# One loop of TensorE's program written out: 32 chunks of a recurrence in a two-layer transformer block

## The chip, the core and the metric

The kernel runs on one core of a Trainium2 chip. The metric is the time on the device in microseconds (us) of one execution. The core's five engines each run a program of their own: TensorE (PE: matrix products, and PEld for its weight loads), VectorE (DVE), ScalarE (ACT), GpSimd (POOL) and SyncE (SP), which here issues the DMAs. They meet at semaphores only.

## The reference

Two layers work on `x` of 16 sequences, 512 tokens and 256 channels. Each layer is an attention-like part and a feed-forward part, each behind a layer norm whose shift, scale and gate come from a condition. The first part of the first layer is a recurrence over chunks of 16 tokens, with 16 heads of 16 channels and a state of two 4 x 16 matrices for each head:

```python
def step(carry, xs):                      # 32 chunks of 16 tokens
    W_in, W_out = carry
    q_t, k_t, v_t, lr_t = xs
    k_h = softmax(einsum('blhd,bDhd->blhD', k_t, W_in)) * lr_t[..., 1:]
    q_h = softmax(einsum('blhd,bDhd->blhD', q_t, W_in))
    qk = einsum('bqhD,bkhD->bhqk', q_h, k_h) * mask
    o_t = einsum('bqhD,bDhd->bqhd', q_h, W_out) + einsum('bhqk,bkhd->bqhd', qk, v_t)
    W_out = W_out + einsum('bnhD,bnhd->bDhd', k_h, v_t)
    for _ in range(2):
        g_out = -attn(W_in, k_t, v_t)
        g_in = -attn(W_out, v_t, k_t)
        W_in = W_in - lr_in * g_in
        W_out = W_out - lr_out * g_out
    return ((W_in, W_out), o_t)
```

Ahead of it stand projections, a short convolution and a normalisation, and behind it the output projection, a low-rank feed-forward part, and the second layer with windowed attention.

## The kernel before

The kernel has three stages, one after the other. The first makes q, k, v, gate and rates for each of the 16 sequences. The second is the recurrence, from about 477 to about 1210 us of the span. The third does the rest in eight pairs of sequences. Every engine has its program written by hand, with loops (`Fori`) that the engine itself runs, and waits on the semaphores of the other engines.

The recurrence has 32 chunks. All heads and sequences are done at once, in tiles that are small for TensorE. Each engine loops over 4 rounds (`ROUNDS`) of 8 chunks (`CPR`), and inside a round its eight chunks are written out. So each engine jumps back to the top of its own loop three times: PE at line 869, ACT at 1310, POOL at 1585, DVE at 1871 (SP's loop covers the two inner rounds, with the outer ones written out). The number of the chunk, and with it the values that semaphores are compared with, depends on the round, so that inside a loop they are worked out in registers.

One chunk on PE, in program order, counted in matmuls as the profile counts them (a product in float32 is two of them, a transpose one; each comes with a weight load of its own):

- `scores` (line 834) of k and q, named a0, and of the earlier state, named a1: 64 and 64 small matmuls, without anything between them;
- transposes L884 (2) and L887, `sums` (L846, 2), a transpose L893, `add_state` (L854, 16);
- `updates` (L841) three times, 64 matmuls each: p1v, p2v and khv;
- transposes L861 (4), L911 and L913, `sums` (2);
- `scores` against the out state, b0 and b1: 64 and 64;
- transpose L925, `add_state` (8), transpose L928, `updates` pb0 (64), `add_state` (8), `updates` pb1 (64);
- transpose L937, `sums` (2), transpose L942, `sums` (2).

That is 630 matmuls and 630 weight loads in a chunk. The other engines work between these: ACT copies a0 out of PSUM (L1326), takes exponents, and spreads the transposed weights into block form (L1292, four instructions at a time), DVE does maxima, sums, products and the other half of the spreads (L1852), and POOL the running sums and outputs (L1609, L1570, L1558). ACT begins a round with a load of its activation table (L1311). The last thing that ACT does in a chunk is the spread of the new in state, for which a0 of the next chunk waits.

Of the kernel before, what the change touches and what calls it, by code (L numbers as in the profile page):

```python
# [20 lines left out]
ROUNDS = CHUNKS // CPR  # L21
# [51 lines left out]
def adaln_two_layers(nc, x, w_in, taps, w_out, ln_g, ln_b, w_in_init, w_out_init, u1, v1, b1, u2, v2, b2,  # L73
                     cond, wmod, w_attn, w_proj, w_r, w_k, w_v, mu, ident_c, blocks_c, parity_c, mask_c, four_c, scan_c, out):
    ctx = ExitStack()
    with ctx:
# [632 lines left out]
        def _(pe):  # L709
# [134 lines left out]
            def sums(j):  # L844

                return pe.matmul(bank[RUN_BANKS[j]][:], causal, kv[:, j], start=True, stop=False, skip_group_check=True)  # L846
# [19 lines left out]
            pe.wait_ge(st_pool.sem, st_pool.at(0, "no_kv"))  # L866
            sums(1)
            sums(0)
            with pe.Fori(0, ROUNDS) as n:
                dve, pool, act, mine = re_dve, re_pool, re_act, re_pe  # L870
                for i in range(CPR):
                    c = n * CPR + i
# [1367 lines left out]
```

## Time and profile before

| | us |
|---|---|
| median of 3 runs | 2533.22 (2533.12 to 2538.01) |
| the profiled execution's own time | 2533.14 |
| its span, first to last instruction | 2531.3 |
| the recurrence's 32 chunks within it | 481.0 to 1208.3 |

In that execution PE is busy for 86% of the span, DVE for 63%, ACT for 62% and POOL for 43%. In the profile an idle stretch of an engine stands with what ended it. [...]

### The profile page before, as it was taken

To read this page: it belongs to the slowest core of one execution; us is meant where nothing else is said; L and a number is where in the kernel's file an instruction comes from. 1 tells how busy PE (TensorE), PEld (TensorE's weight loads), DVE (VectorE), ACT (ScalarE), POOL (GpSimd) and SP (SyncE) were. 2 spreads that over 40 slices of the span, in tenths; PEclk is the share of its full clock that TensorE was granted. 3 is DMA by queue.
4 is the path that set the end of the run, shared out by engine and by line. 5 is a ranking of instruction groups with operands and counts; after the bars stand their busy time and mean duration, and the time that the engine had idled before them with its cause. 6 is when DMAs were issued, how large, how long until landed. Compare 5 with 4: busy or idle time off the path is not lost.

```text
span 2531.3 us, 88431 instructions
## 1 busy us (share of the span) xinstructions
PE 2166.9 (86%) x32563; PEld 1390.6 (55%) x32563; DVE 1596.6 (63%) x3896; ACT 1576.2 (62%) x4079; POOL 1086.6 (43%) x1204
## 2 busy tenths in 40 slices
PE   5999997487788787787389999999999999999898
PEld 4554454255555555455246566575664756647466
DVE  1888886477666666667247477474764747647465
ACT  2788787377676666667248466484654846547464
POOL 0122122377677677667524423344233442334323
PEclk8999999699788888889699999999999999999999
DMA  4455555623233233231421231312213122130120
GB/s 150 126 158 164 162 156 160 119 68 85 66 79 74 68 85 76 56 72 39 137 52 31 71 75 43 94 32 66 67 48 94 42 58 60 52 89 4 39 50 18
DMA packets 403135, 201.57 MB, mean 80 GB/s; under 512 B 273776, under 2 KB 389104, under 8 KB 402688
## 3 DMA queue, kind: packets, MB, share of 16 engines
q1 hardware_dynamic: 402688, 195.65, 29.6%
q8 instruction: 276, 4.52, 0.8%
q14 instruction: 171, 1.40, 0.2%
HBM read 101.67 MB, written 69.27 MB: 68 GB/s over the span
## 4 chain that ended last, share of the span: by engine, by line
PE 55%; ACT 15%; issue 12%; DVE 12%; POOL 3%; DMA 1%; SPq 1%; ACTq 0%; DVEq 0%; POOLq 0%
PE psum L982 11%; PE psum L763 6%; ACT arena L1492 6%; ACT arena L1292 5%; PE psum L1075 4%; DVE arena L1785 4%; PE psum L834 3%; PE psum L846 3%; PE psum L1034 3%; PE psum L841 3%; PE psum L1042 3%; PE psum L1111 3%; PE psum L1148 2%; PE psum L1098 2%; PE psum L1129 2%
## 5 line engine op out<-in xcount | busy, mean ns | idle before, releaser
L1716 POOL TENSOR_TENSOR arena<-arena 128x400 f32<-128x400 f32 x256 | 218.3, 853 | 482.8 <-DVE arena L2132 482.8
L1292 ACT ACTIVATE arena<-psum,scan_sb 64x128 f32<-64x128 f32 x1152 | 308.3, 361 | 106.0 <-PE psum L911 88.4
L1492 ACT ACTIVATE arena<-psum,arena 128x100 f32<-128x100 f32 x1024 | 269.5, 365 | 6.0 <-DVE arena L2124 5.9
L1785 DVE SCALAR_TENSOR_TENSOR arena<-psum,taps_sb,arena 128x511 f32<-128x511 f32 (+2 forms) x288 | 213.8, 747 | 60.7 <-ACT arena L1201 53.9
L1534 POOL TENSOR_TENSOR arena<-arena 128x512 f32<-128x512 f32 x64 | 79.4, 1274 | 359.0 <-ACT arena L1227 359.0
L763 PE MATMUL psum<-arena,w_in_sb 128*128 128x512 f32 x512 | 230.0, 598 | 0.9 <-issue 0.9
L841 PE MATMUL psum<-arena 128*32 128x17 f32 x10240 | 134.9, 191 | 98.3 <-issue 65.1
L1852 DVE TENSOR_TENSOR arena<-psum,scan_sb 64x512 f32<-64x512 f32 x290 | 189.0, 673 | 7.6 <-PE psum L942 7.6
L846 PE MATMUL psum<-arena,scan_sb 128*128 128x512 f32 x264 | 186.5, 799 | 1.9 <-DVE arena L1852 1.9
L841 PEld LDWEIGHTS psum<-arena 128*32 128x32 f32 x10240 | 115.5, 117 | 123.1 <-issue 71.7
L2124 DVE TENSOR_REDUCE arena<-psum 128x4 f32<-128x400 f32 x256 | 146.4, 573 | 57.1 <-PE psum L1098 46.7
L1484 ACT ACTIVATE arena<-psum 100x512 f32<-100x512 f32 x256 | 155.7, 608 | 41.9 <-PE psum L1111 35.7
L1609 POOL TENSOR_TENSOR arena<-arena 128x512 f32<-128x512 f32 x128 | 133.6, 1065 | 93.5 <-ACT arena L1346 88.7
L1111 PE MATMUL psum<-ident,arena 128*100 128x128 f32 x1024 | 162.8, 282 | 4.5 <-ACT arena L1484 0.5
L2128 DVE TENSOR_REDUCE arena<-arena 128x4 f32<-128x400 f32 x256 | 145.6, 569 | 19.7 <-ACT arena L1492 13.6
L763 PEld LDWEIGHTS psum<-arena,w_in_sb 128*128 128x128 f32 x512 | 95.8, 192 | 110.6 <-issue 110.1
L1098 PE MATMUL psum<-arena 64*128 64x100 f32 x2048 | 156.1, 273 | 0.0
L834 PEld LDWEIGHTS psum<-arena 128*32 128x32 f32 x8192 | 89.2, 119 | 106.5 <-ACT arena L1292 77.1
L1558 POOL TENSOR_TENSOR arena<-arena 128x512 f32<-128x512 f32 x132 | 139.6, 1058 | 0.1
L1098 PEld LDWEIGHTS psum<-arena 64*128 64x128 f32 x2048 | 137.2, 190 | 0.0
L834 PE MATMUL psum<-arena 128*32 128x16 f32 (+1 forms) x8192 | 99.1, 195 | 30.1 <-issue 18.9
L1111 PEld LDWEIGHTS psum<-ident,arena 128*100 128x100 f32 x1024 | 102.9, 128 | 35.1 <-ACT arena L1484 12.9
(220 smaller groups left out, 4712.2 us busy)
## 6 DMA issues: line engine op xcount, KB each, us to landing
arena<-arena SPq DMA_DIRECT2D x144, 128.0 KB
arena<-x SPq DMA_DIRECT2D x32, 512.0 KB, 3.9
arena<-gates_d SPq DMA_DIRECT2D x112, 128.0 KB, 4.0
v_rows_d<-arena SPq DMA_DIRECT2D x64, 136.0 KB
k_rows_d<-arena SPq DMA_DIRECT2D x64, 136.0 KB
arena<-k_rows_d SPq DMA_DIRECT2D x128, 68.0 KB, 2.0
arena<-v_rows_d SPq DMA_DIRECT2D x128, 68.0 KB, 2.2
v_d<-arena SPq DMA_DIRECT2D x32, 256.0 KB, 4.3
```

The lines of the kernel that those rows point to most:

```text
L763: mm = pe.matmul(bank[2 + j % 6][:], w_in_sb[:, k, j * P:(j + 1) * P], a_h[:, k], start=(k == 0), stop=(k == KT - 1))
L834: mm = pe.matmul(dst[j * NST:(j + 1) * NST, x], by_tile(st)[:, j, x], tok[:, j, x], start=True, stop=True)
L841: mm = pe.matmul(dst[j * NST:(j + 1) * NST, x], by_tile(pb)[:, j, x], rows[:, j * PP + x], start=True, stop=True)
L846: return pe.matmul(bank[RUN_BANKS[j]][:], causal, kv[:, j], start=True, stop=False, skip_group_check=True)
L982: mm = pe.matmul(B(s, banks[a])[:, j * DIM:(j + 1) * DIM], lhs(k, 2 * a + j), rhs(k), start=(k == 0), stop=(k == KT - 1))
L1098: mm = pe.matmul(B(s, top)[:, k * KEYS:(k + 1) * KEYS], c_qb[s][rows, k, f], c_k[s][rows, k, f], start=False, stop=True, skip_group_check= ...
L1111: mm = pe.transpose(bank[TURNED][0:KEYS, tok(u)], c_soft[s][:, f % 2, u], ident[:])
L1292: ins = act.activation(dst.rearrange("p (t x a) -> p t x a", x=PP, a=INNER)[upper, :, x], src.rearrange("p (t a) -> p t a", a=INNER)[upper ...
L1492: act.activation(c_soft[s][:, f % 2, u], sc, ACT.Exp, bias=c_max[s][:, u:u + 1]).then_inc(c_act.mark(f"exp{s}{f}u{u}"), 1)
L1716: pool.tensor_tensor(soft, soft, c_rec[s].unsqueeze(2).broadcast_to([P, 4, KEYS]), ALU.mult).then_inc(c_pool.mark(f"prob{s}{f}"), 1)
L1785: ins = dve.scalar_tensor_tensor(out=a_acc[:, t, j:TOK], in0=bank[2 + t][:, 0:TOK - j], scalar=taps_sb[:, t % KT, col:col + 1], in1=a_acc[ ...
L1852: return dve.tensor_tensor(dst.rearrange("p (t x a) -> p t x a", x=PP, a=INNER)[rows, :, xs], src.rearrange("p (t a) -> p t a", a=INNER)[r ...
```

## The change

The loop over rounds in PE's program becomes a loop of the language in which the kernel is written, so that all 32 chunks stand in PE's program, and the chunk's number is known when the program is made. The operations, their order and what each waits for stay the same. The programs of the other four engines are the same as before, with their loops.

```diff
@@ -866,7 +866,7 @@
             pe.wait_ge(st_pool.sem, st_pool.at(0, "no_kv"))
             sums(1)
             sums(0)
-            with pe.Fori(0, ROUNDS) as n:
+            for n in range(ROUNDS):
                 dve, pool, act, mine = re_dve, re_pool, re_act, re_pe
                 for i in range(CPR):
                     c = n * CPR + i
```

On PE, from the last `sums` ahead of the recurrence to the first `updates` of its first chunk, before:

```order
L846 MATMUL psum<-arena,scan_sb 128x512
L869 UNCONDITIONAL_BRANCH
L869 ISA
L878 ISA [waits blk_loaded0]
L879 ISA [waits re_dve]
L834 MATMUL psum<-arena 32x32 [waits re_act]
L834 MATMUL psum<-arena 32x32 x31
L834 MATMUL psum<-arena 32x16 x32
L883 ISA
L884 MATMUL psum<-ident,arena 128x128 [waits re_act]
L883 REGISTER_ALU
L884 MATMUL psum<-ident,arena 128x128 [waits re_act]
```

and the same place now:

```order
L846 MATMUL psum<-arena,scan_sb 128x512
L834 MATMUL psum<-arena 32x32 [waits re_act,re_dve,blk_loaded0]
L834 MATMUL psum<-arena 32x32 x31
L834 MATMUL psum<-arena 32x16 x32
L884 MATMUL psum<-ident,arena 128x128 [waits re_act] x2
```

The jump into the loop is gone, and so are the instructions that work out a value to compare with. A matmul that waits for several semaphores has a wait-only instruction ahead of it, which this listing leaves out; it shows all the waits at the matmul.

On PE in the first chunk, from the start of khv to the transpose of the out state (L911), before:

```order
L841 MATMUL psum<-arena 32x17 [waits re_act]
L841 MATMUL psum<-arena 32x17 x31
L907 ISA
L908 REGISTER_ALU [waits re_pool]
L861 MATMUL psum<-ident,arena 128x128 [waits re_act]
L861 MATMUL psum<-ident,arena 128x128 x3
L910 REGISTER_ALU
L911 MATMUL psum<-ident,arena 128x128 [waits re_dve]
```

and now:

```order
L841 MATMUL psum<-arena 32x17 [waits re_act,re_dve]
L841 MATMUL psum<-arena 32x17 x31
L861 MATMUL psum<-ident,arena 128x128 [waits re_act,re_pool]
L861 MATMUL psum<-ident,arena 128x128 x3
L911 MATMUL psum<-ident,arena 128x128 [waits re_dve]
```

The matmuls stand in the same order, and two register instructions and an ISA instruction between them are gone. It is so at every wait of the chunk: each `scores` and `updates` had two register instructions ahead of it. In the program as built, the eight chunks of the loop body were 10,376 instructions with the weight loads, 1297 to a chunk: 1260 of matmuls and weight loads, and 37 for registers, waits and the loop. Now a chunk has 1273, of which 13 are wait-only. PE's whole program grows from 17,047 to 47,405 instructions of 64 bytes; what one execution runs through stays nearly the same, since the loop ran its body four times.

## Rows read from the trace of the kernel before

**Rows 1.** The page: span, PE's instructions, and a DMA queue (packets, MB, share)

```profile
span 2531.3 us, 88431 instructions
PE 2166.9 (86%) x32563; PEld 1390.6 (55%) x32563; DVE 1596.6 (63%) x3896; ACT 1576.2 (62%) x4079; POOL 1086.6 (43%) x1204
q8 instruction: 276, 4.52, 0.8%
```

**Rows 2.** Waits of PE, 477 to 1208 us: us in total, times, longest

```profile
PE psum L841 <- issue: 65.1, 40, 2.5
...
PE psum L834 <- issue: 18.9, 20, 2.9
...
PE psum L834 <- DVE arena L1865: 3.4, 1, 3.4
```

**Rows 3.** Timeline of PE behind the first jump: start, us, what, count, [idle before]

```profile
658.36 1.27 PE L834 MATMUL psum<-arena 128*32 128x32 f32 x80 [2.46 <-issue]
661.50 0.84 PE L834 MATMUL psum<-arena 128*32 128x16 f32 x48 [1.88 <-issue]
662.28 0.69 PE L884 MATMUL psum<-ident,arena 128*128 128x128 f32 x2
...
670.79 0.31 PE L841 MATMUL psum<-arena 128*32 128x17 f32 x13 [2.32 <-issue]
```

**Rows 4.** Busy time (x matmuls) by stretch: PE, PEld, DVE, ACT, POOL, clock, DMA

```profile
661.50:670.79 9.29, 6.73 (x250) 4.74 (x250) 5.54 (x18) 5.03 (x17) 3.57 (x4) 0.81 0.46 104
```

**Rows 5.** Timeline of PE in the round's second chunk: the same columns

```profile
694.31 0.37 PE L841 MATMUL psum<-arena 128*32 128x17 f32 x21 [1.81 <-issue]
...
699.58 0.46 PE L834 MATMUL psum<-arena 128*32 128x16 f32 x34 [0.62 <-issue]
```

**Rows 6.** Sequencers of PE and ACT at the jumps: ns min/median/max, first and last start

```profile
L869 PEldq COMPARE_BRANCH  x4: 83/3568/4014, 654.4 to 1207.3; - x4
...
L1310 ACTq COMPARE_BRANCH  x4: 40/45/45, 655.2 to 1207.4; - x4
```

**Rows 7.** Timeline of all engines around the first jump, 653 to 658.5 us

```profile
655.08 1.13 ACT L1292 ACTIVATE arena<-psum,scan_sb 64x128 f32<-64x128 f32 x4 [0.64 <-PE psum L942]
...
658.42 0.69 DVE L1865 TENSOR_REDUCE arena<-arena 128x32 f32<-128x512 f32 x1 [2.66 <-POOL arena L1558]
658.43 1.28 ACT L1311 ACT_TABLE_LOAD   x1 [2.22 <-issue]
```

**Rows 8.** Timeline of ACT behind the three jumps

```profile
659.72 0.45 ACT L1326 ACTIVATE arena<-psum 128x128 f32<-128x128 f32 x2
...
844.59 0.45 ACT L1326 ACTIVATE arena<-psum 128x128 f32<-128x128 f32 x2
...
1026.16 1.28 ACT L1311 ACT_TABLE_LOAD   x1 [1.85 <-issue]
```

**Rows 9.** Timeline of PE behind the second and third jump

```profile
843.55 0.88 PE L834 MATMUL psum<-arena 128*32 128x32 f32 x80 [2.87 <-issue]
846.70 0.84 PE L834 MATMUL psum<-arena 128*32 128x16 f32 x48 [2.27 <-issue]
847.47 0.69 PE L884 MATMUL psum<-ident,arena 128*128 128x128 f32 x2
...
1030.51 0.84 PE L834 MATMUL psum<-arena 128*32 128x16 f32 x48 [1.75 <-issue]
1031.28 0.69 PE L884 MATMUL psum<-ident,arena 128*128 128x128 f32 x2
```

**Rows 10.** PE's sequencer ahead of b1: two register instructions, first and last start

```profile
L921 PEldq ALU_OP  x32: 32/32/32, 493.7 to 1200.6; - x32
...
L922 PEldq ALU_OP  x32: 32/32/32, 493.8 to 1200.7; - x32
```

**Rows 11.** Timeline of PE in the first chunk of the first round

```profile
495.05 0.40 PE L834 MATMUL psum<-arena 128*32 128x16 f32 x26 [0.49 <-issue]
...
501.20 0.84 PE L841 MATMUL psum<-arena 128*32 128x17 f32 x47 [0.94 <-issue]
```

## What I predict, and how

> **What bounds the kernel now.** The change touches PE's program in the recurrence, 727 of the 2531 us of the span, so I read only that stretch closely: first the waits of PE there, then the timeline of PE alone, then the other engines around the moments at which a loop starts again. PE had no shortage of work: in 40 plus 20 places it stood still for "issue" [rows 2], which means that no semaphore held it and its instructions had not come. These stalls sum to 65.1 + 18.9 = 84.0 us, and a 61st one, of 3.42 us at the third jump, is booked on DVE because another wait happened to end last. The chain of work of a chunk runs through PE (a0 and a1, transposes, updates, sums) and back through ACT and DVE, with no second path beside it, so a stall of PE here is time of the kernel unless a wait for ACT follows at once.
>
> **What the stalls are.** The queue that fetches PE's instructions moved 4.52 MB in 276 transfers [rows 1], 16.4 KB each. PE ran 2 x 32563 = 65,126 matmuls and weight loads; with some 2,800 instructions of its sequencer that is 246 to a transfer, so one transfer is 256 instructions of 64 bytes, the last ones partly used. The spacing bears it out: between the stalls that end at 661.50 and 670.79 [rows 3] lie 250 matmuls [rows 4], 500 instructions with the weight loads and about 12 of the sequencer, which is 2 x 256. So PE stands at borders of 256 instructions when it reaches one before the next block has arrived. From border to border at least 3.14 us pass (658.36 to 661.50, [rows 3]), in the updates 3.6 to 4.2. Work that takes longer than that hides the fetch; 128 small matmuls in a row take 1.3 to 1.9 us and don't.
>
> There are two kinds of these stalls. At each of the three jumps back PE's sequencer sits in the branch for 3.6 to 4.0 us [rows 6], PE idles 2.46, 2.87 and 3.42 us, and stands a second time 80 matmuls later, 1.88, 2.27 and 1.75 us [rows 3, 9]: the second block is asked for only when the first has come. Together 8.75 + 5.90 = 14.65 us. The remaining 84.0 - 11.23 = 72.8 us (the five of the six that are booked on issue taken off) fall inside straight code, 2.3 us to a chunk, most of it as one stall in khv: 2.32 and 1.81 us [rows 3, 5], with one of 0.62 in b1 [rows 5].
>
> **Term 1: the three jumps.** The simple sum would give back all 14.65 us. But the other engines keep their loops and jump at the same moment. ACT's branch is at 655.2 [rows 6] and takes 45 ns, yet ACT's next instruction, the table load, starts at 658.43, and DVE's first at 658.42 [rows 7], both 3.2 us behind their jumps, although ACT had finished its spreads at 656.21. They are refetching as well. Without PE's jump a0 can start at about 656.3, but the copy of a0 (L1326) still waits for ACT, and only then can L884 turn it. So what PE can gain is the time between the end of ACT's copies and L884: 662.28 - (659.72 + 0.45) = 2.11; 847.47 - (844.59 + 0.45) = 2.43; in the third, where the table load ends at 1026.16 + 1.28 = 1027.44 and the copies could follow, 1031.28 - 1027.89 = 3.39 [rows 3, 8, 9]. Sum 7.9 us. The bounds are 0 (DVE or ACT come later still) and 14.65. I take 7.9.
>
> **Term 2: the register instructions.** A chunk loses 33 register and similar instructions and 4 others, and gets 13 wait-only ones. One follows the other by 0.1 us (493.7 and 493.8, [rows 10]). If all 24 fewer were on the path, it would be 2.4 us a chunk, 77 us in all, but nearly all run while PE is still busy or waits for ACT. They show only where PE has its own work behind it and no one to wait for: between b0 and b1, and behind khv. Two places of 0.1 us, of which I count 0.06 each, 32 times: 4.0 us. Bounds 0 and 2 x 0.1 x 32 = 6.4. The matmuls, their order and all other engines' programs cost what they did.
>
> **Term 3: where the borders fall.** This is the part that the diff doesn't show. In the loop a chunk has 1297 instructions, five blocks and 17, so each chunk's borders lie some 8 matmuls earlier than the last one's (13 matmuls of khv left behind the stall in the first chunk, 21 in the second, [rows 3, 5]), and each round begins anew. Now a chunk has 1273, five blocks less 7: the borders move 3.5 matmuls later in each chunk and never start again. Counted in the built program, they lie at matmuls 82, 209, 336, 462 and 589 of the first chunk (336 is in khv, with 6 left). From chunk 19 on they pass over the places that they have in the loop today, and I expect today's 2.3 us there. In chunks 1 to 18 the places are new.
> - In chunks 5 to 12 the border leaves khv and falls into b0, behind two slow `sums` and a wait. The khv stall goes (2.0 us, between the two rows), but the stretch from pb0 to the end of pb1 shortens to about 2.9 us of work for a fetch of 3.1 to 4.2, and a stall of about 1.1 comes there. Net -0.9 us, 8 times: -7.2 us. Bounds: 0, and -2.0 x 10 if chunks 3 to 12 lose the khv stall and nothing comes.
> - A block is asked for late if PE meets a long wait soon after a border. In the first chunk 26 matmuls are left at the border of 495.05, then PE waits, and it stands again at 501.20 for 0.94 us though 6.15 us have passed [rows 11]. In two of the four rounds it was so. Now 18 borders have at most 27 matmuls ahead of a wait (b1's end in chunks 0 to 4, pb1's end in 4 to 11, a1's end in 9 to 13): 18 x 0.94 / 2 = +8.5 us. Bounds: 0, and 18 x 1.9 = 34 if each is as long as a stall in khv.
>
> Term 3 together: +1.3 us.
>
> [...]
>
> **The sum.** From the profiled execution's own 2533.1 us (2531.3 of span and 1.8 around it; the median of the runs is 2533.2, the same): 2533.1 - 7.9 - 4.0 + 1.3 = 2522.5, say 2523 us. PE's later loop over pairs of sequences also sits at other borders now, but its matmuls are long, and I count nothing for it.
>
> **The rivals.**
> - *The new borders are free.* In chunks 3 to 12 no stall follows the khv one that goes, and blocks are never late: -20 instead of +1.3, 2533.1 - 7.9 - 4.0 - 20 = 2501 us. For it: in these chunks each border lies near `sums` of 1 to 2 us. Against it: the stretches of a chunk together have 20 us of work for five fetches of 3.1 to 4.2, so little is left for luck.
> - *Late blocks make it slower.* Each of the 18 borders before a wait costs 1.9 us, a full fetch behind the wait: +34.2 - 7.2 - 7.9 - 4.0 = +15.1, 2548 us. It decides from a mean of 1.06 us over these 18 on, where the sum crosses zero. For it: the request at 495.05 came late. Against it: in two of four rounds the same place cost nothing.
> - *The jump was covered.* ACT and DVE, which jump at 655.2 too, stand in for all of PE's stall, and the register instructions were hidden: terms 1 and 2 are zero, 2534.4 us, no change.
>
> **How the numbers follow.** 0.2% is 5 us, about what a measurement of this kernel can tell from no change. Forecast (2523, with 2514 to 2532 for its own spread) 0.45; free borders 0.13; covered jump 0.20; late blocks 0.22. The forecast's spread crosses 2528, so 0.37 of it counts as faster and 0.08 as the same. Faster: 0.37 + 0.13 = 0.50; same 0.08 + 0.20 = 0.28; slower 0.22. The range leaves out the far part of the free borders and of the late blocks, some 0.1 each: 2506 to 2544 us.
>
> **What the profile after would show.** Term 1: no branch at line 869, a0 of chunks 8, 16 and 24 right behind ACT's spreads, then PE idle until ACT's table load and copies are done, with ACT's gap of some 2 us as before. Term 2: b1 right behind b0, and none of the ALU rows of lines 921 and 922. Term 3: issue stalls at L841 and L834 at other places, fewer in khv in chunks 5 to 12, some at pb1's end and in a1, and a total of issue waits between 65 and 85 us; over 95 us says late blocks, under 60 free borders. What would make it wrong above all is the size of a stall at a place where today's loop never has a border, since every price of term 3 is carried over from other places.

## The result, and the profile after

The changed kernel is slower. Its median is 2579.9 us (2575.8 to 2588.6, 4 runs) against 2534.1 us (2533.1 to 2538.0, 4 runs) for the kernel before: a ratio of 1.0182, 95% interval 1.0154 to 1.0211. That is 46 us more, where 10 us less was forecast, and outside the range. The profiled execution of it, the slowest of its four, took 2588.6 us, 55.5 more than the one of before, and its page begins so:

```profile
span 2586.8 us, 87666 instructions
...
PE 2199.7 (85%) x32563; PEld 1414.2 (55%) x32563; DVE 1598.7 (62%) x3896; ACT 1576.9 (61%) x4079; POOL 1087.3 (42%) x1204
...
q8 instruction: 263, 4.31, 0.7%
```

PE ran the same 32563 matmuls as before [rows 1] but was busy 33 us longer with them, and 13 blocks of instructions fewer were fetched. Next, each group of 8 chunks of the recurrence as a window, of the kernel after and then of before (start:end, length, busy time of each engine, granted clock of TensorE, share of the DMA engines, GB/s):

```profile
480.70:696.80 216.10, 160.65 (x5041) 108.21 (x5040) 122.74 (x359) 121.63 (x408) 127.78 (x151) 0.76 0.26 58
696.80:891.00 194.20, 151.79 (x5045) 101.95 (x5045) 123.00 (x360) 122.76 (x409) 125.88 (x149) 0.80 0.31 71
891.00:1075.50 184.50, 148.56 (x5040) 99.28 (x5041) 122.40 (x360) 122.87 (x409) 128.25 (x153) 0.82 0.33 74
1075.50:1265.80 190.30, 152.41 (x5042) 102.86 (x5042) 122.60 (x361) 122.61 (x409) 129.36 (x155) 0.79 0.23 52
```

```profile
481.00:658.40 177.40, 140.02 (x5045) 94.32 (x5046) 121.25 (x359) 121.09 (x408) 127.62 (x151) 0.90 0.31 71
658.40:843.60 185.20, 147.93 (x5045) 97.47 (x5048) 122.04 (x360) 123.11 (x410) 127.77 (x152) 0.84 0.33 74
843.60:1027.50 183.90, 143.29 (x5041) 97.57 (x5042) 122.87 (x361) 123.45 (x410) 128.64 (x153) 0.87 0.33 75
1027.50:1208.30 180.80, 145.76 (x5042) 96.54 (x5042) 121.53 (x360) 121.17 (x408) 125.12 (x149) 0.86 0.24 55
```

The loss is all in the recurrence: 785.1 against 727.3 us, 57.8 more, of which 38.7 lie in the first eight chunks and 9.5 in the last eight. PE was busy 613.4 instead of 577.0 us, so 36.4 of the 57.8 are the same matmuls at a lower granted clock, and 21.4 are idle time. The busy times of DVE and ACT are the same within 1.5 us a window, those of POOL within 4.3.

The waits of PE in the recurrence after (engine, line, what ended the wait: us in total, times, the longest; "issue" stands where the profile shows nothing that PE waited for):

```profile
PE psum L841 <- issue: 47.5, 33, 2.7
PE psum L834 <- issue: 46.0, 24, 2.7
...
PE psum L854 <- issue: 3.5, 3, 1.3
```

With one of 1.2 us at L861, shown in the timeline below, and one of 0.2 at L846 that is 98.4 us for issue, with no jump among them, against 87.4 with the three jumps [rows 2]. In straight code it was 72.8. Stalls moved from khv (in L841, 65.1 before) to a0, a1, b0 and b1 (L834, 18.9 before). Chunk 3 of the kernel after, which took 28.2 us, on PE's timeline (start, length, engine and operation, count, idle time before it and what ended it):

```profile
565.47 0.97 PE L834 MATMUL psum<-arena 128*32 128x32 f32 x92
569.02 0.50 PE L834 MATMUL psum<-arena 128*32 128x16 f32 x36 [2.57 <-issue]
...
569.84 1.02 PE L846 MATMUL psum<-arena,scan_sb 128*128 128x512 f32 x2
...
577.28 0.27 PE L861 MATMUL psum<-ident,arena 128*128 128x128 f32 x1 [1.22 <-issue]
...
582.62 0.30 PE L834 MATMUL psum<-arena 128*32 128x16 f32 x6 [1.96 <-issue]
...
589.18 0.56 PE L841 MATMUL psum<-arena 128*32 128x17 f32 x25 [1.07 <-issue]
...
589.93 1.92 PE L846 MATMUL psum<-arena,scan_sb 128*128 128x512 f32 x2
```

The stalls stand at matmuls 92, 345, 472 and 599, where the prediction had counted the borders (92, 346, 472, 599 after 3 shifts of 3.5). So the places were right. But four of five borders stall, for 6.8 us in all. The rows of L846 show the second part of the loss: at 569.84 two `sums` took 1.02 us, with a granted clock of 1.00 in that stretch, and at 589.93, behind the stalls, 1.92 us, with one of 0.50.

**When blocks are asked for.** The trace has the start of each instruction fetch, a transfer of 16,384 bytes in queue q8. Every wait of PE for issue in the recurrence, 60 before and 62 after, ended 2.2 to 3.0 us behind the start of such a transfer, which itself took 0.9 to 1.7 us: PE stood there for a block that had not come. In the kernel after, 28 of 159 started more than 2.7 us behind the matmul that crossed the border, in the kernel before 5 of 160; the others mostly 0.8 to 1.6 us behind it. The 28 are the borders at 306 to 346 (of chunks 0 to 3 and 28 to 31), at 462 to 476 and at 589 to 627, and three others. Each of these groups has a wait for another engine within 44 matmuls behind the border (b0's at 350, pb0's at 488, the next a0's at 630). A wait close behind is not enough, though: the borders at a1's end (109 to 127, with L884's wait at 128) and those ahead of khv's wait (258 to 275, wait at 278) were asked for after 1.1 to 1.8 us. What sets those waits apart is not shown. From this came the theory that I tested: *a border that lies closely ahead of a wait has its next block asked for only when the wait is over; the stall comes at the border after it, and the clock falls behind the stall.* The rivals were that the written-out program costs more wherever its borders lie, and that the instructions taken away from the waits, not the borders, make the difference.

### The profile page after: what moved, and what is told of

It reads as the page before. It is cut to its first block, busy times and chain, and to the rows that moved or that the text cites. A ratio compares the mean times of both kernels' runs of the same rounds, so it can differ in the third digit from the quotient of the medians.

```text
span 2586.8 us, 87666 instructions
## 1 busy us (share of the span) xinstructions
PE 2199.7 (85%) x32563; PEld 1414.2 (55%) x32563; DVE 1598.7 (62%) x3896; ACT 1576.9 (61%) x4079; POOL 1087.3 (42%) x1204
## 4 chain that ended last, share of the span: by engine, by line
PE 58%; DVE 13%; issue 12%; ACT 11%; POOL 2%; DMA 1%; SPq 1%; DVEq 1%; ACTq 0%; POOLq 0%
PE psum L982 11%; PE psum L763 6%; ACT arena L1492 5%; PE psum L846 4%; PE psum L1075 4%; DVE arena L1785 4%; PE psum L841 4%; PE psum L834 3%; PE psum L1034 3%; PE psum L1042 3%; PE psum L1111 3%; ACT arena L1292 2%; PE psum L854 2%; PE psum L1148 2%; PE psum L1098 2%
## 5 line engine op out<-in xcount | busy, mean ns | idle before, releaser
L1292 ACT ACTIVATE arena<-psum,scan_sb 64x128 f32<-64x128 f32 x1152 | 310.3, 361 | 118.2 <-PE psum L911 72.8
L841 PE MATMUL psum<-arena 128*32 128x17 f32 x10240 | 142.7, 198 | 76.7 <-issue 47.5
L846 PE MATMUL psum<-arena,scan_sb 128*128 128x512 f32 x264 | 194.8, 834 | 2.1 <-DVE arena L1852 1.9
L841 PEld LDWEIGHTS psum<-arena 128*32 128x32 f32 x10240 | 127.1, 128 | 97.4 <-issue 50.0
L834 PEld LDWEIGHTS psum<-arena 128*32 128x32 f32 x8192 | 92.0, 120 | 134.9 <-issue 63.8
L834 PE MATMUL psum<-arena 128*32 128x16 f32 (+1 forms) x8192 | 102.0, 196 | 56.8 <-issue 46.0
```

What stands on the lines that cost most here:

```text
L834: mm = pe.matmul(dst[j * NST:(j + 1) * NST, x], by_tile(st)[:, j, x], tok[:, j, x], start=True, stop=True)
L841: mm = pe.matmul(dst[j * NST:(j + 1) * NST, x], by_tile(pb)[:, j, x], rows[:, j * PP + x], start=True, stop=True)
L1292: ins = act.activation(dst.rearrange("p (t x a) -> p t x a", x=PP, a=INNER)[upper, :, x], src.rearrange("p (t a) -> p t a", a=INNER)[upper ...
```

## Experiments

All but e11 use idle instructions: PE increments a semaphore that nobody waits for. With 7 in each chunk a chunk has 1280 instructions, 5 x 256, and its borders stay in one place through all 32 chunks. A number of them ahead of the recurrence, where PE waits for the end of the first stage, sets the place. Where one profile is compared with another, "recurrence" is the time from a0 of chunk 0 to the last `sums` of chunk 31. The kernel before ran beside them in 2546.1 us (e1 to e4), 2529.7 (e5 to e8) and 2542.5 (e9 to e11), and eleven times on one chip between 2528.1 and 2545.7 us, so single totals are good to some 0.7% (17 us) only.

### Borders held in one place

```diff
 (kernel after)
+            for _ in range(96):          # e1; none in e2
+                hold(pe)
             phase_a_done(pe)
...
                     sums(0)
+                    for _ in range(7):
+                        hold(pe)
```

> The changed kernel with 7 idle instructions on PE's sequencer at each chunk's end (an increment of a semaphore that nobody waits for) and 96 ahead of the recurrence, where PE waits anyway. A chunk is then 1280 instructions, 5 x 256, and the borders stay at matmuls 34, 161, 288, 414 and 541 of all 32 chunks, as in chunk 23 of the changed kernel (21.1 us). If the place of the borders decides: 21 to 22 us a chunk, the recurrence 690 us, the whole 2490 to 2500 us. If the written-out program is slow wherever its borders fall: 24.5 us a chunk as its mean over the 32, the whole about 2590 us.

> The same with the 7 idle instructions a chunk and none ahead, so that the borders stay at matmuls 82, 209, 336, 462 and 589 of all chunks, as in chunk 0 of the changed kernel (chunks 0 to 4: 26.8 to 30.2 us). If the place decides: 28 us a chunk, the recurrence 890 us, the whole about 2695 us. If written-out code has one price wherever its borders fall: about 2590 us, and the same as e1_fixed_34.

Measured: e1 2517.0 us (recurrence 710.8), e2 2661.2 us (859.0). Two programs that differ in 96 idle instructions, run once, are 144 us apart; leaving out chunks 0, 8, 16 and 24, a chunk took 22.0 us in the mean in e1 and 26.7 in e2. So written-out code has no price of its own, and the place decides. Both sizes were off: e1 was expected at 2490 to 2500, e2 at 2695. Windows over the recurrence of e1 and of e2:

```profile
480.70:1191.40 710.70, 566.90 (x20163) 385.25 (x20162) 487.04 (x1440) 488.90 (x1634) 509.47 (x603) 0.87 0.31 70
```

```profile
480.30:1339.30 859.00, 649.34 (x20163) 436.33 (x20162) 490.71 (x1440) 492.17 (x1636) 513.42 (x608) 0.75 0.25 58
```

Of the 148 us, 82 are PE's busy time at the lower clock (0.75 against 0.87). In e2 a chunk looks like this:

```profile
614.07 0.59 PE L834 MATMUL psum<-arena 128*32 128x16 f32 x47 [0.48 <-issue]
...
622.77 0.30 PE L841 MATMUL psum<-arena 128*32 128x17 f32 x7 [2.10 <-issue]
...
629.18 0.42 PE L834 MATMUL psum<-arena 128*32 128x16 f32 x17 [1.93 <-issue]
...
635.55 0.72 PE L841 MATMUL psum<-arena 128*32 128x17 f32 x36 [0.87 <-issue]
```

In e2 the fetches behind 336, 462 and 589 started more than 2.7 us behind the border in each of the 32 chunks, 96 of 160; in e1 only 3 did. In e1 one stall of this size is left in a chunk, in khv, as in every version with its borders held:

```profile
892.91 0.95 PE L843 MATMUL psum<-arena 128*32 128x17 f32 x55 [2.06 <-issue]
```

### The loop with its borders moved, and the written-out program with its instructions back

```diff
 (e3, kernel before)
+            for _ in range(176):
+                hold(pe)
             phase_a_done(pe)
 (e4, kernel after: one ahead of each group of waits, 24 a chunk)
+                    hold(pe)
                     pe.wait_ge(dve.sem, dve.at(c, "xk"))
                     pe.wait_ge(act.sem, act.at(c, "xk"))
```

> The kernel before, its loop kept, with 176 idle instructions on PE's sequencer ahead of the recurrence, so that each round's borders fall from matmuls 120, 242, 365, 490, 617 in its first chunk to 62, 186, 312, 435, 560 in its last. These are places in which chunks 0 to 7 of the changed kernel took 24.4 to 30.2 us, where this loop now takes 21 to 22. If the place alone decides: 4 to 5 us more in each of some 24 chunks, the whole 2630 to 2660 us. If the register instructions of the loop keep the requests early wherever the borders fall: within 20 us of the kernel before, 2515 to 2555 us.

> The changed kernel with one idle instruction of PE's sequencer put back ahead of each wait where the loop has a register instruction (24 a chunk). Chunks 0 to 7 then have their borders within 1 matmul of the loop's first round, and as many instructions between them. If what was lost is the place of the borders and the instructions at the waits: chunks 0 to 7 take 175 to 182 us as in the loop (177.4) and not 216 as in the changed kernel, and the whole is 2515 to 2550 us. If written-out code is slower by itself: 200 us or more for these eight chunks, the whole 2580 or more.

Measured: e3 2583.6 us, 37.5 more than the kernel before beside it. The loop is no protection; with other borders it is as slow as the changed kernel. It fell between my two expectations: the place decides, at some 1.2 us a chunk over all 32, not the 3 to 4 expected. e4 took 2581.9 us. Its first eight chunks, with borders and instruction counts of the loop, took 185.8 us, against 177.4 in the loop and 216.1 in the changed kernel; that is most of the way back (I expected 175 to 182). The whole missed its 2515 to 2550, because I had not thought the place through: without a jump that starts the borders anew, they go on by 8.5 matmuls a chunk and reach bad places in chunks 9 to 16 and 25 to 31. These chunks took 22.6 to 28.1 us, and 32 fetches of e4 started over 2.7 us late. So the jump that the change took away did one useful thing: it set the borders back to 80 each time, and eight chunks took them only to 22. I call that chance; nothing in the code asks for it.

### The distance from a border to the next wait

```diff
 (e5: 52 ahead, 7 at the chunk's end; e6: the 7 between khv and b0; e9: 4 of them there, 3 at the end)
+                    hold(pe)             # e6: twice here
                     pe.wait_ge(pool.sem, pool.at(c, "on"))
                     pe.wait_ge(act.sem, act.before(c, "oev"))
                     turn_out().then_inc(mine.mark("ot"), 1)
+                    hold(pe)
                     pe.wait_ge(dve.sem, dve.at(c, "wok"))
...
+                    hold(pe)             # e6: twice here
                     pe.wait_ge(dve.sem, dve.at(c, "xo"))
```

> As e1_fixed_34, but with 52 idle instructions ahead of the recurrence, so that the borders stay at matmuls 56, 183, 310, 436 and 563. Chunks 28 to 30 of the changed kernel, with borders at 52 to 59, took 24.5 to 25.0 us, while the loop took 20.3 to 22.9 us with its borders at 47 to 55. If a border wants some 90 instructions between itself and the next wait (310 has 80 up to b0's wait at 350), the next block is asked for only when b0 runs and b1 stalls for about 2 us: 24.5 us a chunk, the whole about 2590 us. If only the place within the chunk counts and 34 to 56 is all good: 22 us a chunk, 2515 us.

> The same with the 7 idle instructions of a chunk not at its end but between khv and b0 (2 ahead of the wait of L861, 1 each ahead of those of L911, L913 and sums, 2 ahead of b0's), so that 87 instead of 80 instructions lie between border 310 and b0's wait. The 4th border moves from 436 to 432, the 5th from 563 to 560. If the distance to the wait decides, the block is asked for ahead of b0 and the stall in b1 shrinks from about 2 to under 1 us: 21.5 to 22.5 us a chunk, the whole 2500 to 2530 us. If the distance plays no part: the same as e5_fixed_56 within 10 us.

> As e6_fixed_56_mid, with only 4 of the 7 idle instructions between khv and b0 (3 at the chunk's end): 84 instructions between border 310 and b0's wait, 80 in e5_fixed_56 (2606 us) and 87 in e6_fixed_56_mid (2524 us). If the request goes out at a fixed distance behind the border: the result is like one of the two, within 15 us of 2606 or of 2524, and tells on which side of 84 the distance lies. If the cost falls evenly with the instructions added: about half way, 2560 us.

Measured: e5 2606.4 us (recurrence 804.7), e6 2523.7 (719.4), e9 2536.4 (729.0). With the same instructions in number, 7 idle ones moved within the chunk are worth 83 us. This is the test that decides for the distance; the last two borders of a chunk move by 3 or 4 matmuls as well, but their blocks were late once in 64 times in e5 and never in e6. In e5 the fetch behind border 310 started 3.7 us behind it (the median of 32 chunks), in e9 2.3, in e6 2.1, and in kernels with that border at 288 or 300 1.2 us. All 32 of e5 started behind b0's first matmul (by 0.1 to 1.0 us), all 32 of e6 ahead of it (by 0.3 to 1.7). So between 80 and 84 instructions the cost falls off steeply; whether the rest of it is a step or a slope stays open, since e9 and e6 lie closer together than the scatter of single runs. One chunk of each, e5 first, shows b0, b1 and the stall that goes:

```profile
893.55 0.45 PE L843 MATMUL psum<-arena 128*32 128x17 f32 x33 [1.11 <-issue]
...
896.10 0.74 PE L836 MATMUL psum<-arena 128*32 128x16 f32 x64 [0.16 <-DVE arena L1856]
897.07 0.37 PE L836 MATMUL psum<-arena 128*32 128x16 f32 x21 [0.24 <-ACT arena L1296]
899.82 0.70 PE L836 MATMUL psum<-arena 128*32 128x16 f32 x43 [2.38 <-issue]
```

```profile
894.10 0.45 PE L843 MATMUL psum<-arena 128*32 128x17 f32 x33 [1.88 <-issue]
...
897.38 1.90 PE L836 MATMUL psum<-arena 128*32 128x16 f32 x128
```

The queue of instruction blocks in e5 shows no transfer from 893.6 to 897.0; from 897.0 to 899.8 it shows this one, which starts at 897.03, 0.9 us behind the start of b0:

```profile
q8 instruction: 1, 0.02, 2.8%
```

In e6 there is none from 894.1 to 896.0, and from 896.0 to 897.4, ahead of b0, this:

```profile
q8 instruction: 1, 0.02, 4.3%
```

The windows of the two recurrences give the price of 32 late blocks at this place (e5, then e6):

```profile
481.20:1285.90 804.70, 630.99 (x20163) 424.26 (x20162) 490.31 (x1440) 491.40 (x1636) 512.45 (x606) 0.77 0.27 62
```

```profile
483.10:1202.50 719.40, 570.58 (x20163) 382.52 (x20162) 488.17 (x1440) 489.70 (x1636) 511.65 (x606) 0.87 0.30 69
```

85.3 us for 32 is 2.7 us each: 0.8 of idle time and 1.9 of the same matmuls at a lower clock. It is no constant: e2 has 93 more late blocks than e1 for 148 us, 1.6 each, since the stalls behind them differ by place (in the chunk shown above 1.93 us behind 336, 0.87 behind 462 and 0.48 behind 589).

### A good place, and the other engines' jumps

```diff
 (e7: 72 ahead, 7 at the chunk's end; e8: 72 ahead, the 7 between khv and b0; e10: e8 and)
-            with act.Fori(0, ROUNDS) as n:
+            for n in range(ROUNDS):
...
-            with dve.Fori(0, ROUNDS) as n:
+            for n in range(ROUNDS):
 (e11: the kernel before with these two)
```

> As e1_fixed_34, but with 72 idle instructions ahead, borders at matmuls 46, 173, 300, 426 and 553. Border 300 has 100 instructions up to b0's wait. By the distance to the wait it is as good as 34: 22 us a chunk, the whole 2510 to 2525 us. If the cost rises evenly from 34 to 56: half way to e5_fixed_56, about 2550 us.

> As e7_fixed_46, with the 7 idle instructions of a chunk between khv and b0 as in e6_fixed_56_mid; borders at 46, 173, 300, 422 and 550. If more instructions ahead of b0's wait only help where the border is within 90 instructions of it: the same as e7_fixed_46 within 8 us. If they always bring the next block forward: 20.5 to 21 us a chunk as in the loop's chunks with their borders at 47, the whole 2480 to 2490 us.

> e8_fixed_46_mid with ACT's and DVE's programs of the recurrence written out over 4 rounds too. In e8 the chunks behind the other engines' jumps (8, 16, 24) took 24.2, 24.1 and 22.9 us, the others 21.9 in the mean. If their own jumps cost that: 5 to 7 us less, about 2503 us. If ACT and DVE, which run 60 to 100 instructions a chunk, now stand at borders of their own: the same or slower than e8_fixed_46_mid.

> The kernel before with ACT's and DVE's programs of the recurrence written out and PE's loop kept: the other half of the jumps. PE's borders are where they are in the kernel before. In the kernel before the three chunks behind a jump took 27.0, 25.3 and 26.9 us and the three ahead of it 25.6, 24.3 and 25.5, against 22.1 in the mean of the others: some 22 us in all. If PE's own jump costs that, this kernel is within 5 us of the kernel before. If the refetch of ACT and DVE does: 10 us or more faster.

Measured: e7 2511.4 us (recurrence 704.2), e8 2509.6 (705.4), e10 2507.7 (700.0), e11 2536.9 beside 2542.5 for the kernel before. The 7 idle instructions between khv and b0, worth 83 us with the border at 310, are worth nothing with it at 300: again the distance, not the instructions. e10 was expected at 2503, 5 to 7 us under e8; its total is 1.9 under, its recurrence 5.4. e11 is 5.6 us under the kernel before, at the edge of what I called no change, so its total settles little; its chunks do more. Behind PE's own jump they took 27.2, 27.1 and 26.6 us with ACT and DVE written out, as in the kernel before (27.0, 25.3, 26.9); the stall ahead of a0 counts in the chunk before, and those took 23.7, 25.3 and 25.5. POOL and SP keep their loops in all these kernels. PE's jump costs this without theirs, in the same two stalls as in [rows 9]:

```profile
850.77 1.26 PE L834 MATMUL psum<-arena 128*32 128x32 f32 x80 [2.40 <-issue]
853.64 0.84 PE L834 MATMUL psum<-arena 128*32 128x16 f32 x48 [1.60 <-issue]
```

With PE written out and the others in their loops (e8), a0 runs at once and its transpose then waits for ACT; with ACT and DVE written out too (e10) that wait is 0.20:

```profile
830.89 1.30 PE L836 MATMUL psum<-arena 128*32 128x32 f32 x128 [0.48 <-ACT arena L1301]
833.83 0.50 PE L886 MATMUL psum<-ident,arena 128*128 128x128 f32 x2 [1.64 <-ACT arena L1335]
```

```profile
834.21 0.50 PE L886 MATMUL psum<-ident,arena 128*128 128x128 f32 x2 [0.20 <-ACT arena L1335]
```

Chunks 8, 16 and 24 took 24.2, 24.1 and 22.9 us in e8, and 21.2, 21.1 and 20.8 in e10. The kernels of e8 and e10 then ran in five rounds on one chip:

> The kernel of e8_fixed_46_mid, timed in five rounds: PE's program written out with 7 idle instructions in each chunk and 72 ahead of the recurrence, the other engines' loops kept. One run gave 2509.6 us beside 2529.7 for the kernel before on the same chip, 0.8% less. If the place of the borders is all that the changed kernel lost: 0.7 to 1.1% faster than the kernel before, 2510 us. If single runs of such kernels scatter by as much: an interval that holds 1.

> The kernel of e10_all_unrolled, timed in five rounds on the same chip: ACT's and DVE's programs written out too. Its chunks 8, 16 and 24 took 21.2, 21.1 and 20.8 us where those of e8_fixed_46_mid took 24.2, 24.1 and 22.9. If those jumps cost that: 3 to 8 us faster than e12_pe_fixed_timed. If it was scatter: the same within 2 us.

Measured, with a median of 2537.5 us (2528.1 to 2545.7) for the kernel before: e12 2517.1 us (2508.2 to 2530.4), ratio 0.992, interval 0.990 to 0.9941; e13 2505.7 us (2501.5 to 2507.5), ratio 0.9881, interval 0.9861 to 0.9901. So unrolling PE's loop does gain 0.8% once its borders are held, and the version that beats both kernels is e13, 1.2% faster than the kernel before. It is 11.4 us below e12, more than the 3 to 8 expected.

## Why the prediction was wrong

**What bounds the kernel: right.** PE, stalls for issue, one transfer for 256 instructions. The borders stand where they were counted.

**Term 1, the jumps, -7.9 us: about right.** What replaces the jump is ACT's table load and copies, as said (1.64 us in the row of e8). In the changed kernel the stretch from the end of a chunk's last `sums` to L884 took 3.77, 3.39 and 3.48 us at the three places, against 6.38, 6.78 and 7.21 us before [rows 3, 9]: 9.7 us less in all. The second of them, before and after:

```profile
839.56 1.12 PE L846 MATMUL psum<-arena,scan_sb 128*128 128x512 f32 x2
```

```profile
889.46 1.03 PE L846 MATMUL psum<-arena,scan_sb 128*128 128x512 f32 x2
...
893.88 0.50 PE L884 MATMUL psum<-ident,arena 128*128 128x128 f32 x2 [1.45 <-ACT arena L1326]
```

Part of that can be the granted clock, which no run holds still. The rival of the covered jump falls with it.

**Term 2, the register instructions, -4.0 us: not found.** In chunks 3 to 6 of e4, which has 24 idle instructions in their place and borders at 30 to 56, a chunk took 20.6 to 22.6 us; the kernels without them and with borders at 34 or 46 took 21.7 to 22.0 in the mean. And e8, with 7 idle instructions a chunk behind khv where e7 has them at the end, took 1.2 us longer in the recurrence, within the scatter. In one place they did good, which I had not seen: between khv and b0 they carry a border over the distance. In the changed kernel chunks 28 to 31, with borders that the loop also had, have late blocks at 306 to 316 and took 23.7 to 25.0 us.

**Term 3, the borders, +1.3 us: this step failed.** The mechanism was named in its second point ("a block is asked for late if PE meets a long wait soon after a border"), and the term was sized wrongly in three ways: in place of +1.3 us it came to some 67 us in the profiled execution (57.8 more in the recurrence, and 9.7 saved on the jumps), 55 by the medians.
- *The price.* I took 0.94 us and halved it, since in two of four rounds nothing was seen. That was one stall read at one border. e5 against e6 gives 2.7 us for a late block. In the changed kernel 67.5 us for 23 more late blocks are 2.9 each, 2.4 by the medians, with all that the borders do booked on the late blocks. Other pairs give less: 1.6 (e2 against e1) and 2.0 (e3 against the kernel before, 31 late blocks against 5, 50.8 us). So the price is 1.7 to 3 times the 0.94 us, and which one holds depends on the place.
- *The count.* I counted 18 borders with at most 27 matmuls ahead of a wait. 13 of them were late (b1's and pb1's ends), the five at a1's end were not; and the distance goes further, to some 40 matmuls or 80 instructions. So 12 more were late that I had not counted: 336 to 346 and 589 to 599 in chunks 0 to 3, and 306 to 316 in chunks 28 to 31. I had taken chunks 19 to 31 at today's price, while the last eight cost 9.5 us more.
- *The clock.* All prices were idle times. Nothing in the sum stood for what follows a stall, and that is 36.4 of the 57.8 us.

The 7.2 us that chunks 5 to 12 were to win by losing the stall in khv did not show: that stall went, but one of 1.4 to 2.7 us came in a0 or a1 of each of them, where I had put one of 1.1 us at pb1's end, and they took 23.8 to 26.7 us. The rival of late blocks had the right sign and its criterion was met (98.4 us of issue, over 95), but its 2548 us held 18 late blocks at 1.9 us, idle time alone. The free borders fell.

The prediction's two readings of the jumps are borne out by the trace of the kernel before (PEldq in [rows 6, 10] is PE's sequencer). The second block behind a jump is asked for after the first has come: the first jump's two transfers in q8 start at 655.38 (it takes 1.20 us) and at 658.75, 2.2 us behind the end of the first, and at the other jumps it is 2.1 and 2.0 us. That ACT and DVE refetch fits two transfers of 8,192 bytes in the other instruction queue, q14, at 656.20 and 656.32, between their branches (655.2) and their next instructions (658.4). In straight code most of the five borders of a chunk are hidden in the best version, e13, but a stall in khv stands in each of its chunks, 55.1 us in a recurrence of 697.6.

## What to carry to other kernels

Before unrolling a loop of an engine that is fed by blocks of instructions, count the loop's instructions against the block and look where the borders will fall: if a block's work can be shorter than its fetch (here 128 small matmuls took 1.3 to 1.9 us, and from border to border at least 3.1 passed in the kernel before and 2.9 in e11, from 850.77 to 853.64), the place of the borders can be worth more than the jump. In the one place where the distance to the next wait was varied, 84 instructions were enough and 80 were not. A few idle instructions, padding the body to a whole number of blocks, hold a border at a good place. Price a stall of TensorE by a pair of kernels or by windows with the clock in them, not by its idle time alone.

## What the runs showed that I had not expected

- The next block is asked for late when a wait stands closely behind the border: 3.7 us behind it at 80 instructions, 2.3 at 84, 2.1 at 87, 1.2 at 100 and more. What in the sequencer causes this is not settled.
- The granted clock alone spreads a kernel's time by more than this whole forecast. e8 and the profile of e12 are the same kernel; in the recurrence it stood idle for 146.6 and 145.1 us, and yet took 18.7 us longer the second time, at 0.85 instead of 0.88. The two windows:

```profile
481.40:1186.80 705.40, 558.77 (x20163) 380.75 (x20162) 487.96 (x1440) 488.69 (x1636) 511.42 (x606) 0.88 0.31 71
```

```profile
480.60:1204.70 724.10, 578.99 (x20163) 389.98 (x20162) 488.20 (x1440) 489.88 (x1634) 510.29 (x603) 0.85 0.30 69
```

- That the clock falls because of the stalls is read from their order in the timelines and from e5 against e6, where 25 us of idle time came with 60 us of slower matmuls. No run held the stalls and changed the clock.
